# Linear attention and cross-attention in one block, without a barrier between them

## The edit

Both attentions now stand in one function and one block. Buffers of cross-attention lie in buffers of linear attention that are done with: the stack in the weights WQ, WK, WV, `v_aug` in WU, `num_sb` and others in WO, `probs` in `qT` and `xT_split`, `parts` in `xT_raw`. The PSUM banks are the same eight; the last two tiles use other banks than the rest. The weights' turning and the mask rows are made after the first group, two of the four first q and k projections stand in the last group, and the rest of the setup is interleaved with the last two tiles. `k_sb` and `v_sb` go from four slots to two. The ring of `ps_b` uses two banks until the steps begin, and three from there.

```diff
+        stack = sb("stack", [P, SLOTS, 2, 4, T], F32R)
+        w_u = sb("w_u", [P, 2, KC, D], F32R)
+        v_aug = lent("v_aug", [P, 2, NC, H, 32], w_u)
...
+        w_split = [stack[:, WQ], stack[:, WK], stack[:, WV], w_u[:], w_o[:]]
...
+        ps_q0, ps_o, ps_t, ps_w = ps_a[0][:, 0], ps_a[0][:, 1], ps_a[1][:, 0], ps_a[1][:, 1]
+        ps_k, ps_v, ps_u, ps_kv = ps_b[0][:], ps_b[1][:], ps_b[2][:], ps_pv[:]
+        def out_banks(t):
+            last = isinstance(t, int) and t >= NT - 2
+            return (ps_u, ps_kv) if last else (ps_t, ps_w)
...
             def free_half(b, o):
+                if 2 * b + o == 0:
+                    sp.wait_ge(q_made, KC * GROUPS)
+                elif 2 * b + o < SLOTS:
+                    sp.wait_ge(proj_made, 3 * (NT - 1) + 2 * b + o)
...
+            store_rows()
+            load_router(sp, A, R)
+            sp.wait_ge(rows_stored, 16 * 6)
+            load_rows(0, 0)
+            move_parts(0, 0)
+            move_parts(0, 1)
+            sp.wait_ge(kv_made, NT // 2)
+            load_ctx(1)
+            load_rows(0, 1)
+            move_parts(0, 2)
+            move_parts(0, 3)
+            load_rows(1, 0)
+            sp.wait_ge(o_gated, NT)
+            for b in range(1, 4):
+                load_mask(b)
```

GpSimd, behind the last group:

```diff
+            head_scale(NT - 1)
+            gate(NT - 1, 3)
+            pool.wait_ge(proj_made, 3 * NT)
+            nc.gpsimd.memset(v_aug, 1.0).then_inc(consts_set, 1)
+            pool.wait_ge(consts_set, 2)
+            fill_v(0, 0)
+            token_rstd(NT - 2)
+            fill_v(0, 1)
+            token_rstd(NT - 1)
             split(1, 0)
             split(1, 1)
```

ScalarE, behind the last group:

```diff
+            keep_qk(0, 2, 0)
+            square(NT - 1, ps_u)
+            keep_qk(0, 2, 1)
+            keep_qk(0, 3, 0)
+            keep_qk(0, 3, 1)
+            keep_v(0, 0)
+            keep_v(0, 1)
+            keep_oT(NT - 2)
+            keep_v(0, 2)
+            keep_v(0, 3)
+            keep_oT(NT - 1)
             keep_max(0)
             load_max(0)
+            for h in range(2):
+                keep_qk(1, 0, h)
+            for h in range(2):
+                keep_qk(1, 1, h)
```

VectorE (`meanwhile` puts the reductions of a step between a value handed to GpSimd and its return):

```diff
+            def norm(t, o_bank, meanwhile=None):
...
+                nc.vector.tensor_scalar(o_ss[:], o_ss[:], 1.0 / DV, 1e-24, ALU.mult, ALU.max).then_inc(o_summed, 1)
+                if meanwhile is not None:
+                    reduces(meanwhile)
+                dve.wait_ge(o_scale, t + 1)
...
+                if last:
+                    norm(t + 2, ps_kv, 0)
...
+            group(LAST, False, True)
+            norm(NT - 1, ps_u, 1)
+            split_first(2)
+            reduces(2)
+            keep_oT(NT - 2)
+            split_first(3)
+            reduces(3)
+            layernorm(NT - 2, 0, 4)
+            keep_oT(NT - 1)
+            reduces(5)
+            layernorm(NT - 1, 1, 6)
+            reduces(7)
```

TensorE:

```diff
+                if last:
+                    for i in range(2):
+                        for h in range(2):
+                            project_qk(0, i, h)
                 project(g, 0, WK, first)
...
+            group(LAST, False, True)
+            for i in (2, 3):
                 for h in range(2):
                     project_qk(0, i, h)
+            pe.wait_ge(y_added, NT - 2)
+            scores_max(0, 0)
+            scores_max(0, 1)
+            project_v(0, 0)
+            project_v(0, 1)
+            scores_max(1, 0)
+            scores_max(1, 1)
+            transpose_o(NT - 2)
+            scores_max(2, 0)
+            scores_max(2, 1)
+            project_v(0, 2)
+            project_v(0, 3)
+            project_out(NT - 2)
+            scores_max(3, 0)
+            scores_max(3, 1)
+            transpose_o(NT - 1)
             turn_max(0)
+            for h in range(2):
+                project_qk(1, 0, h)
+            scores_max(4, 0)
+            scores_max(4, 1)
+            project_out(NT - 1)
+            for h in range(2):
+                project_qk(1, 1, h)
+            for k in range(5, LEAD):
+                scores_max(k, 0)
+                scores_max(k, 1)
+            pe.wait_ge(y_added, NT)
```

More of the change, by code:

```diff
@@ L1 @@
+import math
 from contextlib import ExitStack
@@ L596, in cross_attention @@
     RING, SLOTS, PARTS = 3, 3, 2
+    DV = 32
+    INV_SCALE = DV ** -0.5
+    GROUPS, TPG = 4, 4
+    GT = TPG * P
+    WQ, WK, WV, WU, WO = range(5)
+    LAST = GROUPS - 1
     with ExitStack() as ctx:
@@ L602, in sem, with lent @@
             return ctx.enter_context(nc.semaphore(name))
+        def lent(name, shape, *owners):
+            size = sum(math.prod(owner.shape[1:]) * 4 for owner in owners)
+            return nc.alloc_sbuf_tensor_at(name, shape, F32, offset=nc.sbuf_base - size)[:]
+        w_raw = stage[:].rearrange("p (i c d) -> p i c d", i=2, c=KC)
+        stack = sb("stack", [P, SLOTS, 2, 4, T], F32R)
+        w_u = sb("w_u", [P, 2, KC, D], F32R)
+        v_aug = lent("v_aug", [P, 2, NC, H, 32], w_u)
+        w_o = sb("w_o", [P, 2, KC, D], F32R)
@@ new lines, in attention @@
+        mean_var2 = sb("mean_var2", [P, 2, 2])
+        rstd2 = sb("rstd2", [P, 2])
+        minus_half2 = sb("minus_half2", [P, 2])
+        q_stack, k_stack = stack[:, :, 0], stack[:, :, 1]
+        num_sb = late[:, 0].rearrange("p (a b) t -> p a b t", a=2)
+        inv_sb, xT_r = late[:, 1, 0:2], late[:, 1, 2:4].rearrange("p a (c t) -> p a c t", c=KC)
+        parts = xT_raw.bitcast(F32R).rearrange("p (a b) t -> p a b t", a=2)
+        v_stage = k_sb[:].rearrange("p a (b c) -> p a b c", b=2)
@@ L634, in cross_attention @@
+        ctx_in = [V["ctx"], v_sb[:]]
+        mask_in = [V["mask"]] + [u_sb[:, i] for i in range(3)]
+        o_all, inv = o_pair, y_sb[:, 0:H * T // P]
         ps_a = [ctx.enter_context(nc.psum_tensor(f"ps_a{i}", [P, 2, T], F32)) for i in range(2)]
@@ L679, in uses_of_ring @@
             order = [("qk", 0, i, h) for i in range(4) for h in range(2)]
-            order += [("v", 0, c) for c in range(NC)]
-            order += [("qk", 1, i, h) for i in range(2) for h in range(2)] + [("max", 0)]
+            order += [("v", 0, c) for c in range(NC)] + [("max", 0)]
+            order += [("qk", 1, i, h) for i in range(2) for h in range(2)]
+            early = len(order)
             for n in range(N):
@@ L689, in uses_of_ring, with ring_bank @@
                 order += [("turn", 2 * b), ("turn", 2 * b + 1), ("logits", b)]
-            return {use: i for i, use in enumerate(order)}
-        USE = uses_of_ring()
+            return {use: i for i, use in enumerate(order)}, early
+        USE, EARLY = uses_of_ring()
+        def ring_bank(at):
+            return ps_b[at % 2] if at < EARLY else ps_b[(at - EARLY) % RING]
         def half_of(b, o):
@@ new lines, in _, with head_scale, gate @@
+            for w in (WQ, WV, WO):
+                pool.wait_ge(w_hi, w + 1)
+                nc.gpsimd.tensor_tensor(w_split[w][:, 1], w_raw[:, w % 2], w_split[w][:, 0].bitcast(F32),
+                                        ALU.subtract).then_inc(w_lo[w], 1)
+            def head_scale(t):
+                pool.wait_ge(o_summed, t + 1)
+                nc.gpsimd.tensor_tensor(o_rn[:], o_ss[:], minus_half[:], ALU.pow).then_inc(o_scale, 1)
+            def gate(t, slot):
+                pool.wait_ge(o_normed, t + 1)
+                pool.wait_ge(u_kept, t + 1)
+                if not (isinstance(t, int) and t < 1):
+                    pool.wait_ge(t_made, t)
+                nc.gpsimd.tensor_tensor(o_sb[:], o_norm, u_sb[:, slot], ALU.mult).then_inc(o_gated, 1)
@@ new lines, in token_rstd, with load_x, group @@
+            def token_rstd(t):
+                pool.wait_ge(y_moments, t + 1)
+                nc.gpsimd.tensor_tensor(rstd[:], mean_var[:, 1:2], minus_half[:, 0:1], ALU.pow).then_inc(y_rstd, 1)
+            def load_x(t, slot):
+                if not (isinstance(t, int) and t < 2):
+                    pool.wait_ge(y_added, t - 1)
+                pool.dma_start(x_tok[:, slot], A["x"][bass.ds(t * P, P), :]).then_inc(x_loaded[slot], 16)
+            def group(g, first, last):
+                t = TPG * g
+                if first:
+                    load_x(0, 0)
+                    load_x(1, 1)
+                else:
+                    head_scale(t - 1)
+                    gate(t - 1, 3)
+                    token_rstd(t - 2)
+                    load_x(t, 0)
+                    token_rstd(t - 1)
+                    load_x(t + 1, 1)
+                if not last:
+                    split_x(g + 1, 0)
+                    split_x(g + 1, 1)
+                head_scale(t)
+                gate(t, 0)
+                head_scale(t + 1)
+                if not last:
+                    split_x(g + 1, 2)
+                gate(t + 1, 1)
+                token_rstd(t)
+                load_x(t + 2, 0)
+                token_rstd(t + 1)
+                load_x(t + 3, 1)
+                if not last:
+                    split_x(g + 1, 3)
+                head_scale(t + 2)
```

(247 more changed lines are left out.)

747 lines of the change are left out of this document (205 added, 542 removed).

## The computation

```python
# linear attention, 16 heads of 32
q = relu(x @ Wq) / sqrt(32); k = relu(x @ Wk) / sqrt(32); v = x @ Wv; u = silu(x @ Wu)
kv = einsum('bhlk,bhlv->bhkv', k, v)
out = srms_norm(einsum('bhlk,bhkv->bhlv', q, kv)) * u
x = layernorm(x + out @ Wo)
# cross-attention: x read as (8, 256 channels, 512), 16 heads of 16
q = Wq x + bq; k = Wk ctx + bk; v = Wv ctx + bv
dot = mask * (q k / 4) - (1 - mask) * 1e6
out = (softmax(dot) * mask) v
x = layernorm(x + out)
# then router, top 4 of 16 experts, layernorm
```

## The kernel as it stood

| | before |
|---|---|
| median of 3 runs | 1685.21 us (1682.8 to 1685.54) |
| the profiled execution's own time | 1696.15 us |
| its span in the trace | 1694.5 us |
| TensorE busy | 1490.7 us (88%) |
| VectorE busy | 946.7 us (56%) |
| ScalarE busy | 711.2 us (42%) |
| GpSimd busy | 812.6 us (48%) |
| mean granted TensorE clock | 0.93 |

### Its profile

How to read it: one execution, slowest core, us unless ns; L and a number is a source line. 1 busy time by engine, 2 the same in 40 slices (tenths; PEclk the granted TensorE clock), 3 DMA queues, 4 the chain that set the end, 5 groups by cost and what they waited for, 6 DMA issues and landing times. The chain is left out here.

```text
span 1694.5 us, 28360 instructions
## 1 busy us (share of the span) xinstructions
PE 1490.7 (88%) x7422; PEld 1033.6 (61%) x7423; DVE 946.7 (56%) x1373; ACT 711.2 (42%) x1328; POOL 812.6 (48%) x656
## 2 busy tenths in 40 slices
PE   6998989549999999998516999999999999999990
PEld 5776767424444444443215788777777887877770
DVE  2324232347787777777066555555555555555554
ACT  4211111117877777777312343434343434343220
POOL 3434332242355465443450554665656586386322
PEclk9999999759999999999557999999999999999995
DMA  5101000273465745561162454665656576374426
GB/s 208 60 14 38 12 25 6 60 113 61 71 98 99 134 88 92 106 102 52 39 240 93 119 129 99 163 159 132 162 134 164 132 199 155 64 206 90 72 50 211
DMA packets 93710, 180.09 MB, mean 106 GB/s; under 512 B 17576, under 2 KB 20392, under 8 KB 93000
## 3 DMA queue, kind: packets, MB, share of 16 engines
q1 hardware_dynamic: 73944, 133.88, 31.1%
q0 software_dynamic: 18544, 44.84, 14.3%
q10 hardware_dynamic: 1152, 0.52, 0.2%
HBM read 115.55 MB, written 33.49 MB: 88 GB/s over the span
## 5 line engine op out<-in xcount | busy, mean ns | idle before, releaser
L1056 DVE TENSOR_REDUCE row_max<-ps_a 128x2 f32<-128x1024 f32 x256 | 300.3, 1218 | 113.7 <-PE ps_a L1156 112.8
L965 ACT ACTIVATE probs<-ps_b 128x512 f32<-128x512 f32 x512 | 278.0, 595 | 55.5 <-PE ps_b L1171 53.0
L1547 POOL TENSOR_TENSOR we_split<-we_raw,we_split 128x512 f32 (+1 forms) x192 | 250.6, 1547 | 95.8 <-ACT we_split L1538 95.8
L1832 PE MATMUL ps_y<-we_split,hT 128*128 x912 | 233.3, 405 | 4.2 <-DVE hT L1763 3.7
L1832 PE MATMUL ps_g<-we_split,xT 128*128 x912 | 230.6, 402 | 5.2 <-issue 4.4
L1832 PE MATMUL ps_u<-we_split,xT 128*128 x912 | 231.7, 403 | 0.0
L1832 PEld LDWEIGHTS ps_g<-we_split,xT 128*128 128x128 f32 x912 | 171.8, 190 | 53.2 <-issue 13.1
L1832 PEld LDWEIGHTS ps_y<-we_split,hT 128*128 128x128 f32 x912 | 167.4, 190 | 41.8 <-issue 6.8
L1832 PEld LDWEIGHTS ps_u<-we_split,xT 128*128 128x128 f32 x912 | 166.5, 189 | 34.9
L1648 POOL DMA_INDIRECT scratch_acc<-x_keep,to_rows x76 | 121.2, 1595 | 113.1 <-issue 52.8
L1698 ACT ACTIVATE hT<-ps_h 128x512 fp32r<-128x512 f32 x76 | 45.3, 597 | 294.2 <-PE ps_h L1813 244.2
(11 more groups left out here) (207 smaller groups left out, 2164.4 us busy)
## 6 DMA issues: line engine op xcount, KB each, us to landing
we_raw<-in_w_expert SPq DMA_DIRECT2D x192, 256.0 KB
q_stack<-parts SPq DMA_DIRECT2D x96, 128.0 KB, 4.6
k_stack<-parts SPq DMA_DIRECT2D x96, 128.0 KB, 6.5
we_bias<-in_b_expert SPq DMA_DIRECT2D x16, 768.0 KB, 4.1
stage<-in_w SPq DMA_DIRECT2D x5, 1024.0 KB, 4.9
xT_raw<-in_xT SPq DMA_DIRECT2D x4, 1024.0 KB, 6.2
x_tok<-in_x POOLq DMA_DIRECT2D x16, 256.0 KB, 3.0
num_sb<-o_sb SPq DMA_DIRECT2D x128, 32.0 KB
```

Source lines behind the costliest of these rows:

```text
L965: nc.scalar.activation(probs[:, n % 3, h], src[:], ACT.Exp, scale=DH ** -0.5).then_inc(b_kept, 1)
L1056: nc.vector.tensor_reduce(out[:, :, i, k % NC], ps_a[i][:], AX.X, ALU.max, negate=True).then_inc(a_kept[i], 1)
L1547: nc.gpsimd.tensor_tensor(lo, W["raw"][:, k, c], hi, ALU.subtract).then_inc(W["lo"], 1)
L1832: mm = nc.tensor.matmul(out[:], left[:, a, c], w[:, bass.ds(par, 1), k, b, c].squeeze(1), start=(n == 0), stop=(n == len(passes) - 1))
```

## Measured

New time over old: 0.9845, so faster.

| | before | after |
|---|---|---|
| median | 1684.63 us (1682.8 to 1685.54, 4 runs) | 1657.8 us (1654.84 to 1662.61, 4 runs) |
| ratio | 1 | 0.9845 [0.9819, 0.9871] |
| last group's last product ends | 295.82 us | 303.22 us |
| first scores (product of the exponentials) | 375.28 us | 349.83 us |
| the seam between the two | 79.5 us | 46.6 us |

What follows compares the result with a forecast made beforehand. Between last group and first scores no engine was full; steps of one chain waited for each other. Saving 79.5 - 4 - 48 = 27.5 us from 1685.2 gave about 1657 us, 8 times in 10 between 1645 and 1671.

Steps and rivals of the forecast that it cites:

- about 48 us: From the last group's end to cross-attention's first scores: the predicted length with both chains interleaved, against 79.5 us before.
- the 34.5 that the prediction took for a lower bound: VectorE's busy time between the last group and the first scores, 34.5 us, claimed to bound that stretch from below.
- 4 us for the delay of the groups: Last group of linear attention: estimated 4 us delay from two stack moves and four small projections put into it.
- the sum's 27.5: Predicted saving between the last group and the first scores: 79.5 - 4 - 48 = 27.5 us.
- The prediction's way to a slower kernel: In-order weave stalls, setup takes its old 79.5 us, shared buffers delay 128 steps by 0.1 us: about 1702 us; slower 0.03.
- TensorE 97% busy there: Cross-attention behind the first scores: TensorE busy 397 of 410 us, so the saving should reach the end undiminished.

## Afterwards

### Why the prediction was right, and which term was mis-sized

**The seam.** The prediction said that in the 79.5 us between the last group and the first scores no engine was full, that the steps of one chain waited for each other, and that interleaving them would leave about 48 us. It is 46.6 us. VectorE was in it for 31.4 us, less than the 34.5 that the prediction took for a lower bound, as part of its work moved ahead of the group's end. The main cause of the 26.8 us is shown: the setup of cross-attention no longer waits for the end of linear attention, and the first scores come at 349.83 instead of 375.28 us. Seven kernels, from the one before to the one with the copies moved, have their first scores between 343.80 and 375.64 us and their medians 1308.0 to 1311.2 us above that.

**What in the change does it.** Three things, and taking out the barrier alone gained nothing. One block without a barrier, with the last two tiles finished first and the whole setup behind them, took 1684.51 us (ratio 1.0002 [0.9978, 1.0026]). With the weights turned and the mask rows made and loaded during linear attention it took 1677.59. With the first two stack moves (the DMAs that bring projected parts into the stack of rows) in the last group besides, 1668.67: the maxima then need not wait for the DMA. With the setup interleaved with the last two tiles in place of these moves, 1670.66, as both interleaved lists then stood on that DMA, TensorE for 10.04 us and VectorE for 13.11. With both, 1657.8. The early moves and the interleaving each take 7 to 9 us alone, and 20 together. What the single block gives is the place for them: buffers and semaphores of both stages are there at the same time.

**The term that was mis-sized.** The prediction charged 4 us for the delay of the groups, by the projections and the stack moves put into the last one. The group ended 7.4 us late. The projections cost 3.4 us of it (250.43 to 253.87 us), about as charged. Another 4.2 were there already at the output projection right ahead of them (247.55 us instead of 243.39), and 0.2 were won back behind. The 4.2 come from work that the prediction did not price: VectorE turns the weights and makes the mask rows right after the first group, in front of a norm for which the second group's output projection waits. That projection waited 3.92 instead of 0.86 us, and after this wait it ran at 5.49 us instead of 3.05. With the same instructions placed where VectorE waits for TensorE's projections, the last group ended at 297.20 instead of 303.22 us and the kernel took 1653.02 us. These 6.0 us are more than the 4.2, as that output projection then starts at 241.52 us, 1.9 us ahead of the kernel before; what wins these 1.9 us stays open. By the timelines the first scores come 25.45 us earlier: the sum's 27.5, less 3.4 for the groups, and 1.4 more for the seam. The medians differ by 26.8, within their spread of that. The two errors run against each other, so part of the closeness of 1657.8 to the forecast 1657 us is luck.

**Whether the steps would lengthen.** The prediction's way to a slower kernel was that the interleaved setup takes its old 79.5 us and that shared buffers delay each of the 128 steps by 0.1 us, 13 us in all. Neither came: the seam is 46.6 us, and the steps take 439.0 us after, 436.9 to 441.6 in the six kernels on the shared buffers, and 451.4 in the one trace of before. From the first scores to the end the medians leave 1308.0 to 1311.2 us in the six, and 1309.4 before. The saved time arrived whole, as the prediction assumed when it saw TensorE 97% busy there.

**What is left open.** What the barrier costs by itself is not known. In the single block with the whole setup behind the last two tiles, GpSimd's memset of `v_aug` runs beside the last layer norm's last step, which took 3.15 us more than usual, and the first projections came 32.1 us behind the group's end (326.13 less 294.00) against 30.4 with the barrier, so without the memset that block would gain about 1.4 us. That is worked out, not measured, and that run also has the first projections of entry 1 at another place, between the two rounds of maxima. The memset stands beside that step in both other runs that finish the tiles first, too (3.70 us each), and not in the interleaved ones, so up to 3 us of what the interleaving gives may be the memset's place.

### What to carry to other kernels

Where two stages meet and no engine is full, the barrier need not be the cost: here it was what waits behind it in one chain, and the block without a barrier gained nothing until its work was put in another order. First start the loads of the second stage while the first still computes, then interleave the lists, because a list that works in order passes every wait on a DMA on to all that stands behind it. And put the setup that is moved forward where its engine is idle: some 3 us of small instructions ahead of a norm cost 4.8 us of the kernel's time here (1657.8 against 1653.02), which came back when they stood beside the projections.

### What the runs showed of the hardware

A VectorE instruction ended only behind a GpSimd instruction that had begun just ahead of it. In the single block with the whole setup behind the last two tiles, the layer norm's last step (128 x 512, float32, SBUF to SBUF) began at 320.98 us, 0.09 behind GpSimd's memset, took 3.70 us where the same line takes 0.55 in the median of the sixteen tiles, and ended 0.28 us after the memset. That agrees with the Trainium skill, "SBUF — State Buffer", section "Who interferes with whom": VectorE in a two-port mode and GpSimd share a pair of ports, whoever comes first holds it for its whole instruction, and the other blocks. A smaller case is the start of the second group in the change, where eight copies of weights took 2.59 us beside GpSimd's product of 1.40 us and 1.57 us where they were moved to. Not every instruction is held: beside the same memset in the change (319.00 to 322.52 us) a cast of 128 x 512 took 1.11 us instead of 0.43 and again ended 0.28 us behind it, while two TENSOR_TENSOR of that size took 0.68, as they do elsewhere.

TensorE's clock fell behind gaps of its own, also in the interleaved setup. The same twelve matmuls of an output projection took 3.07 us for the last but one tile, after a wait of 0.27 us, and 5.49 for the last, after 3.27 us of idle time that followed other small gaps. Their windows, the later one first (the third number from the end is the granted clock):

```profile
334.90:340.40 5.50, 5.50 (x13) 4.34 (x14) 0.00 (x0) 0.00 (x0) 0.00 (x0) 0.50 0.33 74
321.10:324.20 3.10, 3.10 (x15) 2.27 (x14) 3.03 (x3) 0.39 (x1) 2.91 (x3) 1.00 1.09 127
```

0.50 is the lower of the clock's two levels, 1.2 of 2.4 GHz. The second group's first output projection shows the same: after 3.92 us of idle time it took 5.49 us, at a granted clock of 0.51 from 92.90 to 98.40 us and with a DMA share of 0.01. A step that comes late thus can also run longer, and the 2.7 us of delay there became 4.8. The length of one gap does not settle it: behind the same 1.83 us of idle time in the last group, twenty matmuls took 6.42 us in the change, at a granted clock of 0.73, and 4.81, at 1.00, in the single block with the whole setup behind the last two tiles.
